# Local attention scores: half-height mask products, one product for the first 64 queries, and new instruction orders on all engines

### Which function is being tuned?

```python
def attn_layer(x, Wqkv, qs, ksc, Wo):              # 16 heads of 64
    q, k, v = split_heads(x @ Wqkv)
    q, k = l2norm(q) * qs, l2norm(k) * ksc
    q = q * cos * scale + rotate_half(q) * sin * scale
    k = k * cos / scale + rotate_half(k) * sin / scale
    return merge_heads(local_attention(q, k, v)) @ Wo

def local_attention(q, k, v):                      # windows of w = 32 tokens
    # bq: [b, h, nw, 32, 64]; bk2, bv2: a window's keys and those of the window before: 64 keys
    # it, jb: the token number of the query and of the key, -1 for the pad before the first window
    mask = (it < jb) | (it > jb + w) | (jb == -1)
    sim = einsum('bhwie,bhwje->bhwij', bq, bk2) * 8.0
    sim = where(mask, -finfo.max, sim)
    return einsum('bhwij,bhwje->bhwie', softmax(sim), bv2)

for i in range(6):
    x = attn_layer(shift_tokens(x), Wqkv[i], q_scale[i], k_scale[i], Wo[i]) + x
    x = ffn_layer(shift_tokens(x), ...) + x        # layer norm, two projections with a gelu gate, one back
```

### Which lines change?

The mask is written into the accumulator by a product with 64 rows in place of 128: `mask` holds 64 distinct mask rows twice, once in each half of the partitions, and `pick`, a new constant of 64 rows held twice as well, selects for each query the row that applies. The product of bank 0 uses partitions 0 to 63, that of bank 1 partitions 64 to 127. The first two windows, which look at the same 64 keys, are one score product of 64 queries; the other two stay at 32 queries, so 24 products are left of 32. The identity in bfloat16 goes, and one constant more is loaded. The order of the calls in the loop is another on every engine. Below, the loops of the DMA queue and of GpSimd and parts of VectorE's are left out.

```diff
-        ident_bf = sb("ident_bf", [P, P], BF16)
+        pick_in = sb("pick_in", [P, P])
+        pick = sb("pick", [P, P], BF16)
...
-            for dst, name in ((rot, "c_rot"), (mask_in, "c_mask")):
+            for dst, name in ((rot, "c_rot"), (mask_in, "c_mask"), (pick_in, "c_pick")):
...
-            dve.tensor_copy(ident_bf[:, :], c.ident[:, :]).then_inc(zeroed, 1)
+            dve.tensor_copy(pick[:, :], pick_in[:, :]).then_inc(zeroed, 1)
...
             for i in range(0, SLOTS, 4):
-                cosine(i)
                 inverse(i - 1)
                 rotated(i)
+                cosine(i)
+                squares(i)
                 maximum(i)
+                hidden(i, 0)
+                subtract(i)
+                layer_norm(4 + i + 0)
+
                 moments(i)
-                subtract(i)
-                squares(i)
-                hidden(i, 0)
                 rotate(i)
-                layer_norm(4 + i + 0)
-
                 variance(i)
+                denominator(i)
                 hidden(i + 1, 2)
-                hidden(i + 1, 1)
-                denominator(i)
                 inverse(i)
                 rotated(i + 1)
+                hidden(i + 1, 1)
...
             copy_in(-1)
             for i in range(0, SLOTS, 4):
+                gelus(i)
+                copy_qT(i - 1)
                 copy_qk(i)
-                copy_qT(i - 1)
+                square(i)
                 copy_out0(i - 1)
                 copy_out1(i - 1)
-                gelus(i)
-                square(i)
                 copy_qT(i)
+                gelu(i, 2)
+                copy_v(i)
                 copy_kT(i)
-                copy_v(i)
-                gelu(i, 2)
                 copy_p(i)
                 exponential(i)
                 copy_out1(i)
                 copy_out0(i)
 
-                copy_in(i + 1)
                 copy_qk(i + 1)
                 square(i + 1)
-                exponential(i + 1)
+                copy_in(i + 1)
+                copy_p(i + 1)
                 copy_kT(i + 1)
                 copy_v(i + 1)
-                copy_p(i + 1)
+                exponential(i + 1)
+                copy_qT(i + 1)
...
                     for r in range(2):
-                        pe.matmul(psS[:, r, 0:4 * KEYS], ident_bf[:, :], mask[:, :], start=True, stop=False,
+                        rows = slice(DH * r, DH * r + DH)
+                        pe.matmul(psS[:, r, 0:4 * KEYS], pick[rows, :], mask[rows, :], start=True, stop=False,
                                   skip_group_check=True)
                     for ch in range(4):
-                        for w in range(WINDOWS):
-                            k = WINDOW * max(0, w - 1)
+                        for q, size, k in ((0, 2 * WINDOW, 0), (2 * WINDOW, WINDOW, WINDOW), (3 * WINDOW, WINDOW, 2 * WINDOW)):
                             for r in range(2):
                                 rows = slice(DH * r, DH * r + DH)
-                                mm = pe.matmul(psS[WINDOW * w:WINDOW * w + WINDOW, r, KEYS * ch:KEYS * ch + KEYS],
-                                               qT[rows, ch, WINDOW * w:WINDOW * w + WINDOW],
-                                               kT[rows, ch, k:k + KEYS],
+                                mm = pe.matmul(psS[q:q + size, r, KEYS * ch:KEYS * ch + KEYS],
+                                               qT[rows, ch, q:q + size], kT[rows, ch, k:k + KEYS],
                                                start=False, stop=True, skip_group_check=True)
-                                if ch == 3 and w == WINDOWS - 1:
+                                if ch == 3 and q == 3 * WINDOW:
                                     mm.then_inc(s_done, 1)
...
             transpose_in(-1)
             for i in range(0, SLOTS, 4):
+                up(i, 0)
+                transpose_q(i - 1)
                 project_qk(i)
+                up(i, 1)
                 weighted(i - 1)
-                transpose_q(i - 1)
-                up(i, 0)
                 score(i - 1)
+                transpose_q(i)
                 project_v(i)
-                transpose_q(i)
                 transpose_k(i)
-                up(i, 1)
                 transpose_p(i)
-                score(i)
                 up(i, 2)
                 weighted(i)
 
                 project_qk(i + 1)
+                project_v(i + 1)
+                score(i)
+
                 transpose_in(i + 1)
-                project_v(i + 1)
                 transpose_k(i + 1)
-                project_out(i + 1)
                 transpose_p(i + 1)
-
                 project_qk(i + 2)
                 transpose_q(i + 1)
-                down(i + 2)
+                project_out(i + 1)
                 weighted(i + 1)
                 score(i + 1)
+                ffn_transpose(i + 2)
                 transpose_p(i + 2)
-                ffn_transpose(i + 2)
+                project_v(i + 2)
                 transpose_k(i + 2)
+                down(i + 2)
                 transpose_q(i + 2)
-                project_v(i + 2)
+                weighted(i + 2)
+
+                project_qk(i + 3)
                 score(i + 2)
                 transpose_in(i + 3)
-                weighted(i + 2)
-
-                project_qk(i + 3)
-                project_out(i + 3)
                 project_v(i + 3)
                 transpose_k(i + 3)
+                project_out(i + 3)
                 transpose_p(i + 3)
...
-    mask = np.where(masked, f(-3.0e38), f(0.0))
+    mask = np.tile(np.where(masked, f(-3.0e38), f(0.0)).reshape(DH, 2 * WINDOW), (2, 1))
+    row, token = np.arange(DH)[:, None], np.arange(P)[None, :]
+    pick = np.tile((row == np.where(token < WINDOW, token + WINDOW, token % WINDOW)).astype(f), (2, 1))
```

More of the change, by code:

```diff
@@ L1045, in _ @@
             for i in range(0, SLOTS, 4):
+                place(i + 1)
                 place(i)
-                place(i + 1)
                 place(i + 2)
+                place(i + 3)
                 shifted(i + 3)
-                place(i + 3)
                 load_next(i)
@@ L1065, in _ @@
             ln_rstd_pool(pool, c, ln_step, rstd_done)
-            pool.wait_ge(ld_c, 16 * 4)
+            pool.wait_ge(ld_c, 16 * 5)
             pool.wait_ge(zeroed, 5)
@@ L1130, in _ @@
             dve.memset(xsT[HALF:, :, 0:1], 0.0).then_inc(zeroed, 1)
-            dve.wait_ge(ld_c, 16 * 4)
+            dve.wait_ge(ld_c, 16 * 5)
             dve.tensor_copy(mask[:, :].rearrange("p (c k) -> p c k", c=4),
                             mask_in[:, :].unsqueeze(1).to_broadcast([P, 4, KEYS])).then_inc(zeroed, 1)
-            dve.tensor_copy(ident_bf[:, :], c.ident[:, :]).then_inc(zeroed, 1)
+            dve.tensor_copy(pick[:, :], pick_in[:, :]).then_inc(zeroed, 1)
             ln_stats_dve(dve, c, stats_done, ln_step, X)
@@ L1256, in _ @@
             for i in range(0, SLOTS, 4):
-                cosine(i)
                 inverse(i - 1)
                 rotated(i)
+                cosine(i)
+                squares(i)
                 maximum(i)
+                hidden(i, 0)
+                subtract(i)
+                layer_norm(4 + i + 0)
                 moments(i)
-                subtract(i)
-                squares(i)
-                hidden(i, 0)
                 rotate(i)
-                layer_norm(4 + i + 0)
                 variance(i)
+                denominator(i)
                 hidden(i + 1, 2)
-                hidden(i + 1, 1)
-                denominator(i)
                 inverse(i)
                 rotated(i + 1)
+                hidden(i + 1, 1)
+                cosine(i + 1)
                 maximum(i + 1)
+                squares(i + 1)
                 subtract(i + 1)
-                cosine(i + 1)
-                squares(i + 1)
+                rotate(i + 1)
                 denominator(i + 1)
+                normalize(i + 2)
+                inverse(i + 1)
                 add_attention(i + 1)
-                inverse(i + 1)
-                rotate(i + 1)
                 layer_norm(4 + i + 1)
-                normalize(i + 2)
                 cosine(i + 2)
+                rotated(i + 2)
+                squares(i + 2)
+                maximum(i + 2)
+                layer_norm(4 + i + 2)
+                subtract(i + 2)
+                rotate(i + 2)
                 add_ffn(i + 3)
[L1287 to L1290, removed]
                 denominator(i + 2)
[L1292 to L1296, removed]
                 inverse(i + 2)
                 rotated(i + 3)
+                maximum(i + 3)
                 cosine(i + 3)
-                denominator(i + 3)
                 squares(i + 3)
                 add_attention(i + 3)
+                subtract(i + 3)
+                denominator(i + 3)
                 rotate(i + 3)
@@ L1413, in _ @@
                 copy_out0(i)
-                copy_in(i + 1)
                 copy_qk(i + 1)
                 square(i + 1)
-                exponential(i + 1)
```

(33 more changed lines are left out.)

### What does the profiler show before the change?

The page is one execution under the profiler, slowest core; times in us unless marked ns, Lnnn a source line. Parts: engine busy times, 40 slices in busy tenths (PEclk is TensorE's granted clock), DMA queues, the critical chain, the costliest instruction groups (busy, mean ns, idle before and its releaser), DMA issues.

```text
span 2147.1 us, 72127 instructions
## 1 busy us (share of the span) xinstructions
PE 1878.2 (87%) x30548; PEld 1343.6 (63%) x30548; DVE 1654.6 (77%) x2683; ACT 1381.1 (64%) x2428; POOL 1494.0 (70%) x715
## 2 busy tenths in 40 slices
PE   6994190648999999999999999999999999999996
PEld 5773160425666676676666667666667666666765
DVE  5885012558889898888988888888888888898884
ACT  3552030116777777777787877777777777777773
POOL 0000505028888888888888888888888888888883
PEclk9996595769999999999999999999999999999999
DMA  1000141111221112111121111211112211111111
GB/s 45 6 5 22 54 118 44 27 56 45 72 54 38 36 34 75 49 40 37 38 73 50 39 36 37 73 50 40 34 37 55 71 40 36 37 34 42 41 39 26
DMA packets 122702, 95.90 MB, mean 45 GB/s; under 512 B 43809, under 2 KB 112802, under 8 KB 122402
## 3 DMA queue, kind: packets, MB, share of 16 engines
q1 hardware_dynamic: 120354, 87.31, 16.0%
q0 software_dynamic: 2048, 4.20, 0.7%
HBM read 29.59 MB, written 5.24 MB: 16 GB/s over the span
## 4 chain that ended last, share of the span: by engine, by line
PE 59%; ACT 12%; DVE 3%; issue 3%; POOL 2%; DMA 0%; SPq 0%; DVEq 0%; POOLq 0%; ACTq 0%
PE d_psQK L1478 16%; PE d_psM L1575 8%; PE d_psV L1541 6%; PE d_psV L1490 6%; PE d_psS L1561 4%; PE d_psT L1520 4%; PE d_psT L1499 3%; PE d_psT L1510 3%; PE d_psM L1613 3%; ACT L1380 3%; ACT d_gate L1380 2%; ACT d_qT L1359 2%; ACT d_sq L1349 2%; PE d_psM L1600 2%; PE d_psT L1541 2%
## 5 line engine op out<-in xcount | busy, mean ns | idle before, releaser
L1087 POOL TENSOR_TENSOR d_rn<-d_ss,d_mhalf 128x16 f32<-128x16 f32 x192 | 558.5, 2909 | 59.2 <-DVE d_ss L1196 57.8
L1079 POOL TENSOR_TENSOR d_ts<-d_raw,d_tab 128x1024 f32<-128x1024 f32 x192 | 503.8, 2624 | 71.0 <-ACT d_raw L1329 71.0
L1107 POOL TENSOR_TENSOR d_sd<-d_sd,d_rden 128x512 f32<-128x512 f32 x192 | 322.5, 1680 | 105.2 <-DVE d_rden L1173 105.1
L1478 PE MATMUL d_psQK<-d_w_qkv,d_xsT 128*128 128x512 f32 x768 | 383.9, 624 | 3.3 <-ACT d_xsT L1316 2.4
L1188 DVE TENSOR_TENSOR d_tc<-d_psQK,d_tab 128x1024 f32<-128x1024 f32 x192 | 234.8, 1223 | 113.6 <-ACT d_raw L1329 113.4
L1329 ACT ACTIVATE d_raw<-d_psQK 128x1024 f32<-128x1024 f32 x192 | 196.6, 1024 | 110.8 <-PE d_psQK L1478 109.6
L1196 DVE TENSOR_REDUCE d_ss<-d_sq 128x16 f32<-128x1024 f32 x192 | 233.1, 1214 | 13.8 <-ACT d_sq L1349 13.7
L1180 DVE SCALAR_TENSOR_TENSOR d_qr<-d_rn,d_rs 128x1024 f32<-128x1024 f32 x192 | 234.7, 1222 | 5.5 <-POOL d_rn L1087 5.3
L1203 DVE TENSOR_TENSOR d_rs<-d_tc,d_ts 128x1024 f32<-128x1024 f32 x192 | 233.6, 1217 | 0.9 <-POOL d_ts L1079 0.5
L1349 ACT ACTIVATE d_sq<-d_raw 128x1024 f32<-128x1024 f32 x192 | 202.8, 1056 | 4.7 <-ACT d_raw L1329 0.4
L1490 PE MATMUL d_psV<-d_w_qkv,d_xsT 128*128 128x512 f32 x384 | 202.7, 610 | 0.0
(11 more groups left out here) (190 smaller groups left out, 4393.0 us busy)
## 6 DMA issues: line engine op xcount, KB each, us to landing
d_vm<-d_v SPq DMA_DIRECT2D x384, 64.0 KB, 2.1
d_vs<-d_v SPq DMA_DIRECT2D x384, 64.0 KB, 2.1
d_w_qkv<-in_L_ffn_Wqkv SPq DMA_DIRECT2D x36, 256.0 KB, 3.5
b_w<-in_L_ffn_W SPq DMA_DIRECT2D x16, 256.0 KB, 3.1
d_w<-in_l_w SPq DMA_DIRECT2D x18, 192.0 KB, 2.9
d_w_o<-in_l_wo SPq DMA_DIRECT2D x12, 256.0 KB, 5.1
d_xs<-d_Y SPq DMA_DIRECT2D x48, 64.0 KB, 2.0
d_xs<-d_Y SPq DMA_DIRECT2D x48, 56.0 KB, 2.1
```

What stands on the lines that cost most here:

```text
L1079: pool.tensor_tensor(ts[:, i % 2, :, :].rearrange("p (a h) d -> p a h d", a=2), raw[:, i % 2, :, :].rearrange("p (a h) d -> p a h d", a=2) ...
L1087: pool.tensor_tensor(rn[:, i % 2, :], ss[:, i % 2, :], mhalf[:, :], ALU.pow).then_inc(rn_done, 1)
L1107: pool.tensor_tensor(e, e, rden[:, i % 2, :].unsqueeze(2).to_broadcast([P, UH, KEYS]), ALU.mult)\
L1478: mm = pe.matmul(psQK[:, qk, :], xsT[:, n % 2, :], w_qkv[:, l % 2, at:at + UH * DH], start=True, stop=True)
```

### How fast was the old version?

| | |
|---|---|
| time, median of 3 runs | 2145.82 us (2139.88 to 2149.2) |
| the profiled execution's own time | 2148.91 us |
| its span in the profile | 2147.1 us |
| mean granted TensorE clock, as a share of full speed | 0.944 |
| TensorE (PE) busy | 1878.2 us, 87% |
| VectorE (DVE) busy | 1654.6 us, 77% |
| GpSimd (POOL) busy | 1494.0 us, 70% |
| ScalarE (ACT) busy | 1381.1 us, 64% |
| chain that ended last, share by engine | PE 59%, ACT 12%, DVE 3%, issue 3%, POOL 2% |

### What happened to the run time?

Change in run time: +8.0%.

The changed kernel takes 2317.91 us (median of 4 runs, 2316.63 to 2318.06) against 2146.15 us for the kernel before: 1.0803 times as long, 95% interval 1.0779 to 1.0828. It is slower by 172 us. The runs of the kernel before lie within 10 us of each other (2139.88 to 2149.2).

A forecast was written before the change was run, and what follows sets the result against it. TensorE was taken as the local stage's bound. Scores and masks saved 0.27 us per unit, 52 us over 192 units; with 10 us from the orders, 62 us, giving 2084 us, 2045 to 2136 us in 8 of 10 cases.

The forecast's parts named there:

- The score term: In the local stage's score products, 32 short and 16 long records make 0.67 us, saving 0.12 us per unit.
- The mask term: In each local-stage unit, the two mask products can overlap and fall from 0.33 to 0.18 us, saving 0.15 us.
- The orders: In the local stage, new call orders shorten the chain's detour through ScalarE before the second up projection, counted at 10 us.
- The way to the other side: In the local stage, new orders open TensorE-VectorE waits of 0.4 us per unit, 77 us, giving 2161 us; slower 0.10.

### Why was the prediction wrong?

**The main cause.** The merged product alone is enough for the loss: put into the kernel before with nothing else of the change, it gave 2312.72 us, against 2146.15 before and 2317.91 with the whole change; with the 32-query products put back into the changed kernel the time was 2094.14 us. One unit's 48 score records take 2.03 us of TensorE's chain where the 64 before took 0.79. They alternate between tiles of 64 rows by 64 columns and of 64 by 32, a pair of heads at a time, and with each alternation the next burst's weight loads begin only when the burst before has run for 0.24 to 0.26 us. With the same 48 products sorted by shape, one change in place of seven, they took 1.19 us and the kernel 2203.99 us. The Trainium skill, "TensorEngine Tiling (Array Packing)", Key Properties, says: "Mode switching requires drain". By that rule an alternation of shapes costs; this case's traces agree, with 0.14 us for each change of shape that was taken out. What passes in the array during that time, the traces don't show: they give when the next loads start, and only modelled ends of the products before.

**What bounds the kernel.** The prediction took TensorE as the bound of the local stage, busy 679.67 of 700 us, and said that what the scores gain or lose there is nearly all on the path. That was right in the main: TensorE was busy 698.17 of 700 us afterwards, and a score step 1.24 us longer moved the unit from 8.54 to 9.40 us in spite of what the rest of the change saved. It holds for a gain too: with the new orders and all scores as products of 64 queries (a kernel that pairs the last window with keys not its own) the score step was 0.17 us shorter than with 32-query products, 33 us over 192 units, and the time 25 us shorter.

**The score term: the step that failed.** The prediction priced 32 narrow records at 12.3 ns and 16 wide ones at 17.3 ns and added them to 0.67 us, a saving of 0.12 us a unit. Both prices came from steps whose records all have one shape: the scores before (64 rows by 32 columns) and the weighted sum (64 by 64). As prices of one shape they roughly hold: 32 wide records alone took 0.62 us, 19 ns each, and 64 narrow ones 0.79 us. But there four or eight tiles are in use at once, and tiles of two shapes were not: sorted by shape, the narrow products started only after the wide ones. The sum for the mix was 2.03 us, three times the 0.67. Seven changes of shape are the larger part: six of them made 0.84 us. The other 0.40 us of the difference to the 0.79 before is what sorting left: one more change, and, as read from the trace and not separated by a run, products in two or four tiles with no others beside them.

**The mask term.** The prediction had the two mask products fall from 0.33 to 0.18 us by overlapping in the two halves of the array; the 0.18 was an estimate with no measured step behind it. They do overlap (both are done 0.28 us after the first one starts, at 279 ns each), and the step takes 0.22 us. But 0.33 us was the dearest of four units. With the merged product put alone into the kernel before, whose mask products and orders stayed as they were, four units in a row took:

```profile
1213.21 0.25 PE d_psS L1554 x2
...
1218.72 0.22 PE d_psS L1554 x2
...
1232.73 0.32 PE d_psS L1554 x2
...
1237.94 0.28 PE d_psS L1554 x2
```

That is 0.27 us on average, so the saving was about 0.05 us a unit and not 0.15, some 10 us over 192 units. The overlap was right; the size was not, and it was read from one unit.

**The orders.** Shorter waits were counted at 10 us, from a detour of the chain through ScalarE of 6.7 us in every four units. The detour became 3.3 us, as forecast in kind. With the 32-query products back, orders and mask products together saved 53 us; less some 10 us for the mask, the orders are worth about 43 us. The two were not run apart, so this split is an estimate from the trace. The forecast was too small in amount, as TensorE had more to gain than a shorter detour: its idle time fell from 20 us in 700 to 2, 0.22 us a unit. The idle time had also cost clock in the kernel before. Its chain, and the engines' busy time in one short stretch (the number behind the five engines is the granted clock):

```profile
728.45 1.53 issue
...
730.51 3.57 PE d_psQK L1478 x4
...
737.64 1.72 PE d_psQK L1478 x4
```

```profile
730.60:734.00 3.40, 3.40 (x5) 1.34 (x6) 0.68 (x1) 1.03 (x4) 1.58 (x1) 0.50 0.12 26
```

TensorE stood idle for 1.53 us, then its granted clock was 0.50 (the 1.2 GHz level) for 3.4 us, and a projection step took 3.57 us where others took 1.72 or 1.91. This happened six times in 700 to 2100 us of the kernel before, each time behind an idle spell of 1.4 to 1.8 us, and not once there in the changed kernel, whose granted clock was 1.00. Six times half of 3.4 us are 10 us in 164 units, 0.06 us a unit by this estimate.

**The way to the other side.** The strongest way to a slower kernel was seen in the new orders, at 2161 us. The orders were in fact a gain, and the loss came from the term that had been booked as a saving: without the merged product the time was 2094.14 us, with it 2317.91 us. That products of two shapes might not overlap was not among the ways to a slower kernel.

**The sum with the measured terms.** 1.24 us more for the scores and 0.05 us less for the mask are 1.19 us a unit, 228 us over 192 units. 172 us were measured. The other 56 us are about what TensorE's idle time (0.22 us a unit, 42 us) and its clock (0.06 us, 12 us) gave back, by the new orders and because the longer score step filled some waits. With the new orders in both kernels, and next to no idle time of TensorE in either, the mix of shapes cost nearly in full: 2317.91 less 2094.14 us is 224 us, 1.17 us a unit of the 1.24.

### What carries over to other kernels?

Before merging small products on part of the array, list the tile shapes (rows by columns) in the order in which they are issued: fewer instructions in two alternating shapes can take longer than more in one (48 records in two shapes 2.03 us here, 64 in one shape 0.79). If a second shape can't be avoided, issue all products of one shape first (2.03 against 1.19 us here), and check that each shape alone still fills the tiles. A price per record is read from a run of equal records, and it stands only for such a run.

### What did the runs show of the hardware?

- A change of shape inside a run of small float32 products cost about 0.14 us (0.84 us for six), as much as eleven records of the unmixed scores at 12.3 ns. The first weight load of the new shape started 0.14 to 0.15 us after the last product of the old one had started, whichever way the shape changed.
- With one shape the number of tiles in use counts as well as the number of records: 16 records in two tiles of 64 by 64 filled 0.62 us, and 32 records in four such tiles took 0.62 us too.
- In the kernel before, TensorE's granted clock fell to 0.50 for 3.4 us after idle spells of 1.4 to 1.8 us, six times in 1400 us. In the changed kernel, with 2 us of idle time in 700, it stayed at 1.00 there, and also in the kernel sorted by shape, with 16.
